# DLRM interaction tower: products written over the column factors in PSUM, picks made in PSUM tile by tile

## What was changed

The products are written in PSUM over the column factors that they are made from, and `z_raw` is gone: ScalarE's rounding and VectorE's remainder read PSUM, and a new column factor in the same bank waits for the remainder and no longer for the product. The look-up isn't copied to SBUF: VectorE picks each tile in its PSUM place, one tile after the other, and the second tile's look-up waits for the first tile's pick. Tables say at which places of a step look-ups (`LOOK_UP`), picks (`PICK`), sums of pieces (`SUMS`) and ScalarE's rows (`ROWS`) stand; they are new. The ring of medium pieces has eight places in place of six, the ring of small groups four in place of three, and the third gather buffer is a tile of its own and no part of the weights' stage.

```diff
...
 ACT_ROWS = range(*PIECES[-1])
-MRING = 6
-IN_LOW = 5
+MRING = 8
+IN_LOW = 6
...
-SUMS = [(0, 0, 0, 3), (2, 1, 0, 0), (2, 1, 0, 0), (2, 1, 0, 0), (0, 0, 0, 0), (0, 0, 0, 0), (0, 0, 0, 0)]
-ROWS = [(0, 0, 0, 24, 0),
-        (0, 0, 0, 24, 24), (0, 0, 0, 24, 0), (0, 0, 0, 0, 0), (0, 0, 0, 0, 0), (0, 0, 0, 0, 0), (0, 0, 0, 0, 0)]
-LOOK_UP = [(0, 4), (0, 4), (0, 4), (0, 3), (0, 3), (0, 3), (0, 3)]
-TAKE = [(0, 2), (0, 2), (0, 2), (0, 2), (0, 2), (0, 2), (0, 2)]
+SUMS = [(1, 2, 1, 0), (2, 2, 0, 0), (2, 4, 0, 0), (0, 0, 0, 0), (0, 0, 0, 0), (0, 0, 0, 0), (0, 0, 0, 0)]
+ROWS = [(0, 0, 12, 12, 20),
+        (0, 32, 0, 24, 0), (0, 0, 0, 0, 0), (0, 0, 0, 0, 0), (0, 0, 0, 0, 0), (0, 0, 0, 0, 0), (0, 0, 0, 0, 0)]
+LOOK_UP = [(0, 3), (0, 3), (3, 5), (1, 3), (3, 5), (3, 5), (0, 3)]
+PICK = [(1, 2), (1, 2), (2, 4), (1, 4), (2, 4), (2, 4), (0, 4)]
...
 SLOTS = 3
-RING = 3
+RING = 4
...
+        small_sums, small_rest = h2_s[:, 0, 0:NG * R], h2_s[:, 1, 0:NG * R]
...
                     pool.wait_ge(ld_ids_g[1], 16)
-                if c == SLOTS - 1:
-                    pool.wait_ge(w_lo_ready, NZ + 1)
...
                         nc.gpsimd.indirect_dma_start(
-                            out=gather_rows(c)[:, t, j, :], out_offset=None, in_=gathered[j],
+                            out=grows[:, c % SLOTS, t, j, :], out_offset=None, in_=gathered[j],
...
-            def take_lookup(c, t):
-                cols = (NS + MSUB * dense(c)) * R
-                act.wait_ge(looked_mm, c * TPC + t + 1)
-                act.wait_ge(picked, c)
-                nc.scalar.activation(looked[:, t, 0:cols], X[:, 0, 0:cols], ACT.Copy).then_inc(looked_out, 1)
...
                 if k < NZ - 1:
-                    nc.scalar.activation(z_hi[:, 2 * k:2 * k + 2, :], z_raw[:, k % 2, :, :],
+                    nc.scalar.activation(z_hi[:, 2 * k:2 * k + 2, :], halves(COL_BANK[k]),
...
                 else:
-                    nc.scalar.activation(z_hi[:, KC - 2, :], z_raw[:, k % 2, 0, :], ACT.Copy)
+                    nc.scalar.activation(z_hi[:, KC - 2, :], ps[:, COL_BANK[k], 0:CHUNK], ACT.Copy)
...
                 def place(n):
-                    if last:
-                        return
-                    for t in range(TPC):
-                        if TAKE[c][t] == n:
-                            take_lookup(c + 1, t)
-                    some_rows(ROWS[c][n])
+                    if not last:
+                        some_rows(ROWS[c][n])
...
                 nc.vector.tensor_reduce(s_raw[:, c % SLOTS, :, NS + dense(c):NF],
-                                        gather_rows(c)[:, :, dense(c):, :], AX.X, ALU.add).then_inc(grows_used, 1)
+                                        grows[:, c % SLOTS, :, dense(c):, :], AX.X, ALU.add).then_inc(grows_used, 1)
...
-            def pick(c, place, lo, hi):
-                nm, at = dense(c), c % 2 * TPC
-                nb = NS + MSUB * nm
+            def pick(c, tiles, place):
+                nm, s, at = dense(c), c % SLOTS, slice(c % 2 * TPC + tiles.start, c % 2 * TPC + tiles.stop)
+                nb, nt = NS + MSUB * nm, tiles.stop - tiles.start
+                dve.wait_ge(looked_mm, c * TPC + tiles.stop)
...
                 mid = place[:, :, NS * R:nb * R].rearrange("p t (m b r) -> p t m b r", b=MSUB, r=R)
-                for level in range(lo, hi):
+                for level in range(7 if nm else 5):
...
                             x[:, :, :, 0:k],
-                            bits[:, at:at + TPC, 0:nb, 4 - level:5 - level].broadcast_to([P, TPC, nb, k]),
+                            bits[:, at, 0:nb, 4 - level:5 - level].broadcast_to([P, nt, nb, k]),
...
                             mid[:, :, :, 0:k, 0],
-                            tops[:, at:at + TPC, 0:nm, 6 - level:7 - level].broadcast_to([P, TPC, nm, k]),
+                            tops[:, at, 0:nm, 6 - level:7 - level].broadcast_to([P, nt, nm, k]),
...
-            def pick_out(c, place):
-                nm, s = dense(c), c % SLOTS
                 dve.wait_ge(pick_step, 7 if nm else 5)
-                small = place[:, :, 0:NS * R].rearrange("p t (f r) -> p t f r", r=R)
-                ins = nc.vector.tensor_copy(s_raw[:, s, :, 0:NS], small[:, :, :, 0])
+                ins = nc.vector.tensor_copy(s_raw[:, s, tiles, 0:NS], x[:, :, 0:NS, 0])
                 if nm:
-                    mid = place[:, :, NS * R:(NS + MSUB * nm) * R].rearrange("p t (m r) -> p t m r", r=MSUB * R)
-                    ins = nc.vector.tensor_copy(s_raw[:, s, :, NS:NS + nm], mid[:, :, :, 0])
-                ins.then_inc(picked, 1)
+                    ins = nc.vector.tensor_copy(s_raw[:, s, tiles, NS:NS + nm], mid[:, :, :, 0, 0])
+                ins.then_inc(picked, nt)
...
                 s = c % SLOTS
-                dve.wait_ge(picked, c + 1)
+                dve.wait_ge(picked, (c + 1) * TPC)
...
                     dve.wait_ge(rowv_ready, c + 1)
-                if c or k > 1:
-                    dve.wait_ge(z_lo_ready, c * NZ + k - 1 - (k == 1))
...
                 if k < NZ - 1:
-                    nc.vector.tensor_tensor(z_raw[:, k % 2, :, :],
-                                            rowv[:, :].unsqueeze(1).broadcast_to([P, 2, CHUNK]),
+                    nc.vector.tensor_tensor(halves(col), rowv[:, :].unsqueeze(1).broadcast_to([P, 2, CHUNK]),
...
                 else:
-                    nc.vector.tensor_tensor(z_raw[:, k % 2, 0, :], rowv[:, :], ps[:, col, 0:CHUNK], ALU.mult)
+                    nc.vector.tensor_tensor(ps[:, col, 0:CHUNK], rowv[:, :], ps[:, col, 0:CHUNK], ALU.mult)
...
                 if k < NZ - 1:
-                    nc.vector.tensor_tensor(z_lo[:, 2 * k:2 * k + 2, :], z_raw[:, k % 2, :, :],
+                    nc.vector.tensor_tensor(z_lo[:, 2 * k:2 * k + 2, :], halves(COL_BANK[k]),
...
                 else:
-                    nc.vector.tensor_tensor(z_lo[:, KC - 2, :], z_raw[:, k % 2, 0, :],
+                    nc.vector.tensor_tensor(z_lo[:, KC - 2, :], ps[:, COL_BANK[k], 0:CHUNK],
...
+                def place(n):
+                    for t in range(0 if last else TPC):
+                        if PICK[c][t] == n:
+                            pick(c + 1, slice(t, t + 1), X[:, 0:1, :])
...
                     weights_rest(0)
+                place(0)
...
                     weights_rest(2)
-                some(second)
...
                     low_bits((c + 1) // 2)
+                place(1)
+                some(second)
...
                 products_rest(c, 0)
+                place(2)
...
                 products_rest(c, 1)
+                place(3)
...
                 some(third)
-                dve.wait_ge(looked_out, (c + 1) * TPC)
-                pick(c + 1, looked, 0, 7 if dense(c + 1) else 5)
+                place(4)
...
                 sum_gathered(c + 1)
-                pick_out(c + 1, looked)
...
             sum_gathered(0)
-            dve.wait_ge(looked_mm, TPC)
-            pick(0, X, 0, 5)
-            pick_out(0, X)
+            pick(0, slice(0, TPC), X)
...
-                if c > 1 or t:
-                    pe.wait_ge(looked_out, (c - 1) * TPC + t)
+                pe.wait_ge(picked, c * TPC + t)
...
-                    pe.wait_ge(z_ready, c * NZ + k - 1 if k else c * NZ)
+                    pe.wait_ge(z_lo_ready, c * NZ + k - 1 if k else c * NZ)
...
```

More of the change, by code:

```diff
@@ L178, in piece_rows @@
             return place[:, at:at + (hi - lo) * DIM]
-        def gather_rows(c):
-            return grows[:, c % SLOTS, :, :, :] if c % SLOTS < SLOTS - 1 else late_grows
         ids_s = sb("ids_s", [P, TILES, NL], i32)
@@ L196, in tower @@
         stage = sb("stage", [P, KC * H1 + H1 // P * H2], fp32)
-        late_grows = stage[:, (MRING - IN_LOW) * SLOT:(MRING - IN_LOW) * SLOT + TPC * NGAT * DIM].rearrange(
-            "p (t j d) -> p t j d", t=TPC, j=NGAT)
         ids_f = stage[0:NL, 0:BATCH].bitcast(i32)
@@ L215, in tower @@
         tops = sb("tops", [P, 2 * TPC, NM, 2], i32)
-        looked = sb("looked", [P, TPC, XCOLS], fp32)
-        grows = sb("grows", [P, SLOTS - 1, TPC, NGAT, DIM], fp32)
+        grows = sb("grows", [P, SLOTS, TPC, NGAT, DIM], fp32)
         s_raw = sb("s_raw", [P, SLOTS, TPC, NF], fp32)
@@ L225, in tower @@
         rowv = sb("rowv", [P, CHUNK], fp32)
[L226 to L230, removed]
+        mquot = sb("mquot", [P, 2, TILES, NM], fp32)
         z_last = sb("z_last", [LAST_K, BATCH], fp32)
@@ L286, in tower @@
         looked_mm = sem("looked_mm")
-        looked_out = sem("looked_out")
         pick_step = sem("pick_step")
@@ L522, in _ @@
             nc.vector.memset(small_sums, 0.0).then_inc(sums_clear, 1)
-            nc.vector.memset(looked[:, :, NS * R:XCOLS], 0.0)
             dve.wait_ge(quot_clear, 1)
```

## The program it belongs to

```python
e = jnp.stack([tbl_0[ids[:, 0]], ..., tbl_38[ids[:, 38]]], axis=1)   # (2048, 39, 64)
s = jnp.sum(e, axis=-1)
z = s[:, _ROW] * s[:, _COL]             # 741 pairs i < j
h = jnp.concatenate([z, dense_ctx], axis=1)
h = jnp.maximum(h @ W_top1 + b_top1, 0.0)   # 757 -> 512
h = jnp.maximum(h @ W_top2 + b_top2, 0.0)   # 512 -> 256
y = h @ W_top3                              # 256 -> 1
```

## Baseline

| what | value |
|---|---|
| time, median of 3 runs (lowest to highest) | 223.21 us (221.76 to 224.84) |
| the profiled execution's own time, and its span | 225.32 us, 223.5 us |
| mean granted TensorE clock | 0.859 of full speed |
| busy: TensorE, VectorE, ScalarE, GpSimd | 165.7, 158.3, 106.5, 149.3 us |
| chain that ended last | GpSimd 66%, issue 20%, TensorE 9% |
| masked copies in `looked` (5 per chunk, chunks 1 to 7) | 35, 27.5 us |
| copies of look-ups to `looked` on ScalarE | 14, 1189 ns each |
| products into `z_raw`, 128x512 | 16, 686 ns each |
| rows of medium tables summed on ScalarE | 96, 17.2 + 13.7 + 5.7 + 4.7 us |

### Profiler output for the unedited kernel

The page is one execution under the profiler, slowest core; times in us unless marked ns, Lnnn a source line. Parts: engine busy times, 40 slices in busy tenths (PEclk is TensorE's granted clock), DMA queues, the critical chain, the costliest instruction groups (busy, mean ns, idle before and its releaser), DMA issues.

```text
span 223.5 us, 3831 instructions
## 1 busy us (share of the span) xinstructions
PE 165.7 (74%) x1446; PEld 147.8 (66%) x1446; DVE 158.3 (71%) x274; ACT 106.5 (48%) x343; POOL 149.3 (67%) x144
## 2 busy tenths in 40 slices
PE   0289743086905999379939998998898499957994
PEld 0032143076805899269939898998798499947994
DVE  5989984979969975795878988486768337672320
ACT  2199914237800358984674615633561345123121
POOL 4877777787777777777777777787778778600000
PEclk9995555579985599958988999999999999976998
DMA  6999999941689841565111111111100111000000
GB/s 177 410 385 385 356 357 334 417 166 25 182 318 313 304 160 24 177 170 167 18 29 26 29 19 29 27 22 24 32 18 18 32 24 26 18 1 0 4 0 0
DMA packets 10052, 29.20 MB, mean 131 GB/s; under 512 B 3953, under 2 KB 4209, under 8 KB 8881
## 3 DMA queue, kind: packets, MB, share of 16 engines
q1 hardware_dynamic: 4930, 24.02, 29.5%
q0 software_dynamic: 4480, 4.60, 9.5%
q10 hardware_dynamic: 624, 0.35, 0.5%
HBM read 28.95 MB, written 0.01 MB: 130 GB/s over the span
## 4 chain that ended last, share of the span: by engine, by line
POOL 66%; issue 20%; PE 9%; DMA 2%; DVE 1%; ACT 1%; POOLq 1%; DVEq 0%
POOL grows L370 50%; POOL stage L370 16%; PE ps L875 4%; PE ps L895 4%; DMA grows<-gathered,ids_g 1%; PE ps L904 1%; DMA ids_g<-ids_gather 1%; POOLq L166 1%; ACT h_s L458 0%; DVE z_lo L702 0%; PE ps L862 0%; PE ps L843 0%; PE ps L850 0%; ACT s_parts L424 0%; DVE s_cut L680 0%
## 5 line engine op out<-in xcount | busy, mean ns | idle before, releaser
L370 POOL DMA_INDIRECT grows<-gathered,ids_g x106 | 113.3, 1069 | 34.3 <-issue 32.0
L875 PE MATMUL ps<-z_hi,w_hi 128*128 128x256 f32 x192 | 56.8, 296 | 3.7 <-DVE z_lo L702 3.7
L875 PE MATMUL ps<-z_hi,w_lo 128*128 128x256 f32 x192 | 55.0, 286 | 0.0
L875 PE MATMUL ps<-z_lo,w_hi 128*128 128x256 f32 x192 | 54.9, 286 | 0.0
L370 POOL DMA_INDIRECT stage<-gathered,ids_g x34 | 35.8, 1053 | 10.4 <-issue 10.4
L875 PEld LDWEIGHTS ps<-z_hi,w_hi 128*128 128x128 f32 x192 | 37.5, 195 | 4.4 <-issue 2.1
L875 PEld LDWEIGHTS ps<-z_lo,w_hi 128*128 128x128 f32 x192 | 37.5, 195 | 0.0
L875 PEld LDWEIGHTS ps<-z_hi,w_lo 128*128 128x128 f32 x192 | 37.4, 195 | 0.0
L819 PE MATMUL ps<-blocks,hot 128*128 128x128 bf16 (+2 forms) x384 | 26.4, 236 | 6.7 <-DVE blocks L582 3.9
L819 PEld LDWEIGHTS ps<-blocks,hot 128*128 128x128 bf16 (+2 forms) x384 | 24.9, 111 | 7.5 <-DVE blocks L582 4.2
L646 DVE COPY_PREDICATED looked<-bits,looked 128x1408 f32<-128x1408 int32 (+24 forms) x35 | 27.5, 786 | 1.0
(11 more groups left out here) (80 smaller groups left out, 291.6 us busy)
## 6 DMA issues: line engine op xcount, KB each, us to landing
low<-group_rows SPq DMA_DIRECT2D x7, 1024.0 KB, 6.2
low<-medium SPq DMA_DIRECT2D x7, 800.0 KB, 7.8
low<-medium SPq DMA_DIRECT2D x7, 768.0 KB, 5.0
grows<-gathered,ids_g POOLq DMA_INDIRECT x106
stage<-w SPq DMA_DIRECT2D x1, 1536.0 KB, 10.5
stage<-medium SPq DMA_DIRECT2D x1, 800.0 KB
stage<-medium SPq DMA_DIRECT2D x1, 768.0 KB, 5.6
low<-group_rows SPq DMA_DIRECT2D x1, 640.0 KB, 7.2
```

Of the source, the lines that this page charges most:

```text
L370: nc.gpsimd.indirect_dma_start(out=gather_rows(c)[:, t, j, :], out_offset=None, in_=gathered[j], in_offset=bass.IndirectOffsetOnAxis(ap=id ...
L875: ins = nc.tensor.matmul(ps[:, B_H1 + m // 2, m % 2 * CHUNK:(m % 2 + 1) * CHUNK], w[0:n, kc, to], v[0:n, kc, :], start=kc == 0 and m % 2 = ...
```

## A guess before measuring

The prediction took GpSimd's back-to-back gathers, slowed by VectorE's SBUF-to-SBUF work, to bound the kernel. From 223.2 us it took 9 us for faster gathers and added 0.5 us in the tail: about 215 us, range 209 to 221.5.

## Timing with the edit

The edit saved 2.7% of the run time.

The changed kernel takes 216.82 us (median of 4 runs, 216.56 to 217.06), the kernel before 222.88 us beside it: a ratio of 0.9734, 95% interval 0.9678 to 0.9791. The profiled execution took 216.56 us, its span is 214.8 us. Some executions of a kernel run over 1.5% longer than its fastest: a median here is over all runs of a kernel, and a ratio leaves those out.

A forecast was written before the change was run, and what follows sets the result against it.

The forecast's parts named there:

- What bounds the kernel before: GpSimd's 140 gathers, issued back to back from 2.8 to 194.2 us, set the pace; VectorE waited 11.7 us in five steps.
- What slows a gather: VectorE's SBUF-to-SBUF work stretches gathers, 17.5 us in all; after the change they end near 184 us, 9 us earlier.
- Which part of the change does it: Picks and products in PSUM, counted together: 12 us of gather excess after 55 us, of which some 3 us stay.
- That the steps keep up: Without gather waits steps 4 to 6 take 17.2 to 17.9 us each; chunk 7's sums start near 186 to 188 us.
- The danger named: Single look-up place makes TensorE and VectorE take turns: 2 us more in each of seven steps, about 228 us; slower 0.06.
- The tail: After the last sums, tile-by-tile picks, the second look-up's wait and column factors' waits for remainders cost about 0.5 us.
- The sum: Whole kernel: 223.2 - 9 + 0.5, about 215 us.

## Review

### Why the time came out near the forecast, and which steps of it missed

The forecast was 215 us; 216.82 us were measured.

**The main cause.** The kernel before waited for GpSimd's gathers, and these were held up by VectorE instructions with two inputs in SBUF; picking in PSUM took that away, so that the last gather ends at 183.4 us and not at 194.2. Two runs show from both sides that this pace makes the 6 us. With 8 of 140 gathers left out and nothing else changed, the kernel before took 216.0 us; with 8 gathers added whose rows nothing reads, the changed kernel took 221.8 us.

**What bounds the kernel before: right.** The forecast read from the chain of waits that GpSimd issues gathers back to back and that VectorE waits for them. The run with fewer gathers confirms it. One reading was loose: of the 11.7 us that VectorE waited in "five of the steps", 2.95 us stand ahead of the first step and the last 1.80 us are a part; a wait of 1.84 us for the third gather buffer comes on top.

**What slows a gather: right.** The forecast set 17.5 us of the gathers' time down to VectorE's work from SBUF to SBUF, and let 9 us of it go. After the change 6.6 us are left, and the gathers end at 183.4 us where about 184 was said (9 us off 194.2 would have been 185.2). After 55 us the excess fell from 12.0 to 2.0 us, where 3 was to stay. One kernel shows both kinds: with only the products moved to PSUM, a gather beside a remainder that reads PSUM and SBUF took 0.94 us, and one beside a pick whose data and mask both lie in SBUF took 2.22 us. The Trainium skill, page "SBUF — State Buffer", section "Who interferes with whom", states: "A DVE instruction with two SBUF inputs contends with a GpSimd instruction that reads SBUF". A gather reads its row numbers from SBUF (`ids_g`), and the traces agree, at 2.22 us against 0.94. The same section of the Trainium skill infers that a `tensor_tensor` leaves the generation of DMA descriptors alone. A gather beside such a remainder from two SBUF tiles took 1.29 us in the changed kernel with the products put back, so the issue of a gather as a whole is not left alone; which part of it was held up, no run separates.

**Which part of the change does it: mis-sized.** The forecast counted remainders and picks together. With the products back in SBUF the changed kernel took 216.4 us: the last gather came 2.0 us later, and the last sums still had no wait. In the kernel before, products in PSUM alone gave 2.9 us, though the gathers ended 6.5 us earlier; a part of the rest went to column factors that wait for remainders (8.4 us in five waits, where TensorE had waited 3.7 us for remainders before). The forecast charged 0.5 us for that wait, in the tail alone. There it is 1.4 us and replaces one of 1.2; the larger ones stand in the first steps, 3.7 us in step 0 and 1.4 us each in steps 1 and 2.

**That the steps keep up: missed.** The forecast took the old steps 4 to 6 without their gather waits, 17.2 to 17.9 us each, 52.4 us together, and left out the new tables and rings. Measured from cut to cut (VectorE's last split of the row sums, with which TensorE begins the next step) they take 18.9, 19.2 and 16.7 us, 54.8 us together. TensorE now sets their length. These are steps 4 to 6 from TensorE's first matmul on the cuts to the next (us, then TensorE's busy time, the granted clock, DMA):

```profile
136.62:155.68 19.06, 17.43 (x191) 1.00 0.15 28
155.68:174.75 19.07, 17.44 (x191) 1.00 0.14 28
174.75:191.65 16.90, 16.81 (x187) 1.00 0.09 17
```

The kernel before with 8 gathers fewer takes 18.05, 18.05 and 17.06 us for the same steps, with TensorE busy for 17.27, 17.27 and 16.80 us. Most of the difference is one gap in steps 4 and 5. Behind the cuts TensorE waits for ScalarE's copy `s_parts`. The old order had a look-up in that place (the first of the two fences below, kernel before, step 6); the new `LOOK_UP` of steps 4 and 5 leaves TensorE idle for 0.85 us (the second, changed kernel, step 5):

```profile
179.06 0.32 PE L843 MATMUL ps<-ident,s_cut 128*117 128x128 bf16 x2 [3.04 <-DVE s_cut L680]
...
179.74 1.35 PE L819 MATMUL ps<-blocks,hot 128*128 128x128 bf16 x24
180.92 0.27 PE L850 MATMUL ps<-s_parts,select_w 117*128 117x256 bf16 x1
```

```profile
155.68 0.28 PE L818 MATMUL ps<-ident,s_cut 128*117 128x128 bf16 x2
156.81 0.28 PE L825 MATMUL ps<-s_parts,select_w 117*128 117x256 bf16 x1 [0.85 <-ACT s_parts L413]
```

What paid for the longer steps are steps 0 to 3, which end with chunk 4's sums at 132.4 us in place of 135.5. That is the work of `SUMS` and `ROWS` together with the rings. With both back as before, the gathers ended at 182.4 us, and the kernel took 222.0 to 225.6 us. With the rings back alone it took 222.5 us, as ScalarE waited 6.09 us for a piece not yet loaded. With `SUMS` and `ROWS` back alone it took 223.5 us, with three medium pieces summed in step 3 again, which took 21.8 us in place of 18.6. They give nothing without fast gathers either: all of them were in the changed kernel with 8 gathers added, at 221.8 us. So the pace of the gathers is the source of the gain, and tables and rings are the condition under which picks tile by tile don't lose it again. The same change frees room for the rings: `looked` and `z_raw`, 15,360 bytes of each partition, are gone.

**The danger named: the gain was eaten, but not shown to be eaten that way.** Forecast was that turns of TensorE and VectorE at the single look-up place could eat the gain, at 228 us. Without the new tables and rings the gain was eaten. But TensorE's waits for a pick are nearly the same with the gain and without: 5.3 us in the changed kernel (4.6 of it in step 0), 5.4 us with tables and rings back, 5.8 us with `SUMS` and `ROWS` back. What differs in the traces are the lengths of steps 0, 2 and 3; in step 3 the old order has the sums of three pieces and the new one none. What taking turns costs against the kernel before isn't split by the runs; `LOOK_UP` and `PICK` were never varied alone.

**The tail.** The forecast added 0.5 us. From the last sums to the end the changed kernel took 27.3 us. The 27.8 us of the kernel before contain a stretch of low clock (below); with 8 gathers fewer, and the clock at 1.00 there, it took 25.0 us. So the tail is some 2.3 us longer. Most of that is waiting: the last cuts are ready at 189.7 us, but TensorE is busy with chunk 6's layer 1 and begins with them at 191.65 us. From there to the end it takes 23.1 us, against 22.6 us with 8 gathers fewer. That is the 0.5 us in size, but only 0.15 us of it is a longer wait for a remainder (1.38 us against 1.23).

**The sum: close, in part by luck.** The forecast's terms, 9 us less and 0.5 us more, are 8.5 us, and between the two profiled executions the span fell by 8.7 us. But the medians fell by 6.1 us only. The profiled execution of the kernel before took 225.32 us, 2.4 us above its median, and TensorE's layer 2 of chunk 6 ran 2.4 us longer there at the low clock than after the change. That this stretch is the whole 2.4 us is an estimate, since no other execution of that kernel was traced. The steps' miss of 2.4 us was made up by steps 0 to 3, which the forecast had left out.

### What to carry to other kernels

When an engine that issues gathers sets the pace, look at what VectorE does beside its slow issues. Here one input of the picks moved from SBUF to PSUM, with an order of work that lets the steps follow, was worth 6 us although VectorE's work did not shrink (158.3 us busy before, 162.3 us after). When that limit is lifted, ask at once which engine comes next, and whether the order of the others lets the steps follow. Here it was TensorE, busy for 17.4 of 19.1 us of a step, and neither the picks in PSUM with the old order nor the new order with the slow gathers gave anything. And count the SBUF room that such a move frees: here it held the deeper rings that the new order needs.

### What the runs showed of the hardware that was not expected

Of a gather and a pick that contend, only the gather was slowed. A pick of both tiles in `looked` took 4.50 us beside gathers in the kernel before. In the kernel with 8 gathers fewer the last gather ends at 180.7 us, and the pick after it, with no gather beside it, took as long:

```profile
179.78 0.95 POOL L370 DMA_INDIRECT grows<-gathered,ids_g  x1 [0.30 <-issue]
...
184.68 4.52 DVE L646 COPY_PREDICATED looked<-bits,looked 128x1408 f32<-128x1408 int32 x5
```

Even so a masked copy in SBUF is slower than one of the same form in PSUM. Two groups by form of the kernel before, 423 and 261 ns, one copy each:

```profile
L646 DVE COPY_PREDICATED looked<-bits,looked 128x56 f32<-128x56 int32 x1 | 0.4, 423 | 0.0
...
L646 DVE COPY_PREDICATED ps<-bits,ps 128x56 f32<-128x56 int32 x1 | 0.3, 261 | 0.0
```

So although the picks were cut in two, the two of a late chunk cost VectorE 2 x 2.4 us, hardly more than the 4.50 us of one pick for both tiles. Why the place costs that much is not shown.

The clock of TensorE can fall in the tail. Stretches of the kernel before, and below it of the changed kernel (us, then busy of TensorE, weight load, VectorE, ScalarE, GpSimd, then the granted clock, DMA):

```profile
190.00:198.00 8.00, 5.91 (x49) 5.70 (x48) 5.85 (x15) 1.37 (x3) 3.60 (x3) 1.00 0.07 12
198.00:206.00 8.00, 6.83 (x33) 6.15 (x33) 2.63 (x6) 2.25 (x6) 0.00 (x0) 0.58 0.00 1
```

```profile
182.00:190.00 8.00, 8.00 (x69) 8.00 (x70) 6.75 (x19) 1.21 (x4) 1.12 (x2) 1.00 0.05 10
190.00:198.00 8.00, 5.77 (x50) 5.29 (x49) 3.36 (x5) 3.88 (x8) 0.00 (x0) 1.00 0.00 0
198.00:208.00 10.00, 9.93 (x84) 9.76 (x83) 2.80 (x6) 1.79 (x5) 0.00 (x0) 1.00 0.02 2
```

Before, TensorE idled for about 2 of 8 us while it waited for the last gathers, and the next stretch was granted 0.58, a mix of the two levels (1.2 and 2.4 GHz); layer 2 of chunk 6 kept TensorE busy for 5.45 us there. After the change the same layer took 3.07 us. But there too TensorE idled for 2.2 of 8 us, from 190 to 198, and the next stretch kept 1.00, so idling of that size doesn't always cost the clock; what decides it stays open.
